# Adaptive-norm block with attention and routed experts: GpSimd's expert gathers and scatters unrolled, without copies of the index columns

## The diff under test

The two helpers on GpSimd no longer copy a column of `token_i` or `pair_i` into a small buffer before the DMA; the DMA takes its indices from the column itself. The loop `Fori` over pairs of tiles becomes straight code for all 71 tiles, so every wait is on a constant. The order of gathers and scatters is the same. `apart` computes a register value and adds a wait where its argument is a loop register, and does nothing for constants.

```diff
--- before.py
+++ after.py
@@ -199,8 +199,6 @@
         pair_sum = sb("pair_sum", [P, 1, E], BF16)
         token_i = sb("token_i", [P, MAX_TILES], I32)
         pair_i = sb("pair_i", [P, MAX_TILES], I32)
-        token_now = [sb(f"token_now{i}", [P, 1], I32) for i in range(2)]
-        pair_now = [sb(f"pair_now{i}", [P, 1], I32) for i in range(2)]
         expert_i = sb("expert_i", [P, MAX_TILES], I32)
         gap = sb("gap", [P, TILES])
         gap_exp = sb("gap_exp", [P, TILES])
@@ -301,8 +299,6 @@
         s_lane_hot = sem("lane_hot")
         s_slot_mm = sem("slot_mm")
         s_slots_known = sem("slots_known")
-        s_token_now = sem("token_now")
-        s_pair_now = sem("pair_now")
         s_experts_in = sem("experts_in")
         s_tile_in = [sem(f"tile_in{i}") for i in range(2)]
         s_x_mm = sem("x_mm")
@@ -594,25 +590,16 @@
 
             def gather(j, par):
 
-                if not (isinstance(j, int) and j < 2):
-                    apart(pool, j - 1)
-                    pool.wait_ge(s_x_mm, j - 1)
-                pool.tensor_copy(token_now[par][:, :], token_i[:, bass.ds(j, 1)]).then_inc(s_token_now, 1)
-                apart(pool, j + 1)
-                pool.wait_ge(s_token_now, j + 1)
+                pool.wait_ge(s_x_mm, met(j - 1))
                 pool.indirect_dma_start(out=x_tile[:, par, :], out_offset=None, in_=h2_scr,
-                                        in_offset=bass.IndirectOffsetOnAxis(ap=token_now[par][:, 0:1], axis=0))\
+                                        in_offset=bass.IndirectOffsetOnAxis(ap=token_i[:, j:j + 1], axis=0))\
                     .then_inc(s_tile_in[par], 16)
 
             def scatter(j, par):
 
-                apart(pool, j + 1)
                 pool.wait_ge(s_y_out, j + 1)
-                pool.tensor_copy(pair_now[par][:, :], pair_i[:, bass.ds(j, 1)]).then_inc(s_pair_now, 1)
-                apart(pool, j + 1)
-                pool.wait_ge(s_pair_now, j + 1)
                 pool.indirect_dma_start(out=y_scr, in_=y_sb[:, par, :], in_offset=None,
-                                        out_offset=bass.IndirectOffsetOnAxis(ap=pair_now[par][:, 0:1], axis=0))\
+                                        out_offset=bass.IndirectOffsetOnAxis(ap=pair_i[:, j:j + 1], axis=0))\
                     .then_inc(s_y_stored[par], 16)
 
             AHEAD = 4
@@ -621,12 +608,9 @@
             gather(AHEAD, 0)
             pool.wait_ge(s_slots_known, 2)
             scatter(0, 0)
-            with pool.Fori(0, (MAX_TILES - AHEAD) // 2) as i:
-                gather(2 * i + 1 + AHEAD, 1)
-                scatter(2 * i + 1, 1)
-                gather(2 * i + 2 + AHEAD, 0)
-                scatter(2 * i + 2, 0)
-            for j in range(MAX_TILES - AHEAD, MAX_TILES):
+            for j in range(1, MAX_TILES):
+                if j + AHEAD < MAX_TILES:
+                    gather(j + AHEAD, j % 2)
                 scatter(j, j % 2)
```

## What the kernel has to compute

```python
mod = (silu(c) @ wmod).reshape(B, 6, 1, -1)
sa, ca, ga, sb, cb, gb = ...
h = layernorm(x) * (1 + ca) + sa
x = x + ga * attention(h, Wq, Wk, Wv, Wo)          # causal, 16 heads of 8
h = layernorm(x) * (1 + cb) + sb
# experts: D = 128, F = 512, E = 8, TOPK = 2
weights, selected = top_k(h @ gate_kernel, 2); weights = softmax(weights)
rows = h of each (token, choice), sorted by expert
y = (silu(rows @ w0[e]) * (rows @ w1[e])) @ wo[e]
x = x + gb * sum over the two choices of (unsorted y * weight)
```

## Where the time went without the edit

| | us |
|---|---|
| median of 3 runs | 778.43 (776.56 to 780.45) |
| the profiled execution | 779.58, span 777.7 |
| PE busy | 640.5 (82%) |
| DVE busy | 435.5 (56%) |
| ACT busy | 352.3 (45%) |
| POOL (GpSimd) busy | 306.9 (39%) |

### Profiler output for the unedited kernel

How to read it: one execution, slowest core, us unless ns; L and a number is a source line. 1 busy time by engine, 2 the same in 40 slices (tenths; PEclk the granted TensorE clock), 3 DMA queues, 4 the chain that set the end, 5 groups by cost and what they waited for, 6 DMA issues and landing times.

```text
span 777.7 us, 16147 instructions
## 1 busy us (share of the span) xinstructions
PE 640.5 (82%) x4356; PEld 348.7 (45%) x4357; DVE 435.5 (56%) x1721; ACT 352.3 (45%) x820; POOL 306.9 (39%) x533
## 2 busy tenths in 40 slices
PE   3367999999989999999998169999998998979820
PEld 1123455455444454454444146555555555545510
DVE  5475879788767887878866633322222222222227
ACT  1024666666646665666664024333333333333332
POOL 4231233323333232332120115655556665555635
PEclk9998999999989999999999569999999999999965
DMA  7626043340503406042000640111111111101156
GB/s 258 155 68 142 5 104 77 76 106 24 144 19 77 103 23 144 16 108 73 3 16 2 217 131 30 33 34 34 34 34 31 34 34 34 34 27 34 34 152 186
DMA packets 38395, 56.10 MB, mean 72 GB/s; under 512 B 6984, under 2 KB 30536, under 8 KB 37056
## 3 DMA queue, kind: packets, MB, share of 16 engines
q1 hardware_dynamic: 33792, 46.05, 22.6%
q0 software_dynamic: 4544, 9.32, 4.0%
HBM read 39.79 MB, written 15.16 MB: 71 GB/s over the span
## 4 chain that ended last, share of the span: by engine, by line
PE 46%; issue 17%; POOL 16%; DMA 9%; DVE 6%; ACT 3%; POOLq 2%; SPq 0%; ACTq 0%; DVEq 0%
PE pv_ps L1181 11%; PE t_ps L1167 11%; PE s_ps L1153 8%; POOL work L603 7%; POOL y_scr L614 4%; DMA rep<-max_t 4%; DMA work<-h_scr,token_now 3%; PE t_ps L1169 3%; PE misc_ps L1123 2%; PE pv_ps L1229 2%; POOL token_now L600 2%; POOL pair_now L611 2%; DVE rep L1095 1%; PE misc_ps L1208 1%; PE misc_ps L1277 1%
## 5 line engine op out<-in xcount | busy, mean ns | idle before, releaser
L928 DVE CUSTOM_DVE_ANT_0 masked_s<-s_ps,mask_s 128x256 bf16<-128x256 f32 (+3 forms) x512 | 227.0, 487 | 79.3 <-PE s_ps L1153 73.9
L673 ACT ACTIVATE work<-t_ps 128x512 f32<-128x512 f32 (+2 forms) x384 | 197.6, 529 | 131.9 <-PE t_ps L1169 131.1
L1167 PE MATMUL t_ps<-rep 75*128 75x256 bf16 (+3 forms) x512 | 143.4, 306 | 17.5 <-DMA rep<-max_t 8.1
L1153 PE MATMUL s_ps<-rep 72*128 72x256 bf16 (+3 forms) x512 | 135.7, 311 | 13.1 <-issue 10.6
L1071 DVE COPY work<-misc_ps 128x256 f32<-128x256 f32 x71 | 30.1, 424 | 168.5 <-PE pv_ps L1335 168.5
L1169 PE MATMUL t_ps<-mask_t,ident_b 128*128 128x128 bf16 x512 | 103.4, 221 | 0.0
L1167 PEld LDWEIGHTS t_ps<-rep 75*128 75x128 bf16 x512 | 49.1, 98 | 104.6 <-ACT work L673 71.3
L1181 PE MATMUL pv_ps<-work,v_aug 128*9 128x512 f32 (+3 forms) x1024 | 94.5, 442 | 0.0
L614 POOL DMA_INDIRECT y_scr<-work,pair_now x71 | 70.7, 996 | 56.3 <-POOL pair_now L611 52.0
L603 POOL DMA_INDIRECT work<-h_scr,token_now x71 | 70.3, 991 | 53.5 <-POOL token_now L600 52.7
L1343 PE MATMUL s_ps<-rep,work 128*128 x568 | 81.1, 286 | 0.6 <-DVE work L1071 0.6
(11 more groups left out here) (176 smaller groups left out, 801.5 us busy)
## 6 DMA issues: line engine op xcount, KB each, us to landing
rep<-q_scr SPq DMA_DIRECT2D x21, 384.0 KB
rep<-k_scr SPq DMA_DIRECT2D x7, 1152.0 KB
rep<-in_L_ffn_w SPq DMA_DIRECT2D x2, 2048.0 KB, 11.7
rep<-y_scr SPq DMA_DIRECT2D x16, 256.0 KB, 5.3
q_scr<-split_area SPq DMA_DIRECT2D x24, 128.0 KB, 2.4
k_scr<-split_area SPq DMA_DIRECT2D x24, 128.0 KB, 8.2
mod_rows<-mod_scr SPq DMA_DIRECT2D x1, 2944.0 KB, 9.3
h_scr<-h SPq DMA_DIRECT2D x8, 256.0 KB, 2.4
```

The lines of the kernel that those rows point to most:

```text
L673: act.activation(probs[:, slot, heads[0]:heads[-1] + 1, KT_AT[kt]:KT_AT[kt] + KT_W[kt]], t_ps[u % T_BANKS][:, 0, 0:len(heads) * KT_W[kt]] ...
L928: ins = dve.tensor_tensor_reduce(masked_s[:, u % S_BANKS, i * w:(i + 1) * w], s_ps[u % S_BANKS][:, 0, i * w:(i + 1) * w], mask_s[:, SEQ - ...
L1153: ins = pe.matmul(at, q_rep[par][0:PROD, hd, qt * P:(qt + 1) * P], k_rep[par][0:PROD, hd, 0:w], start=True, stop=True)
L1167: pe.matmul(at, k_rep[par][0:ROWS, hd, kt * P:(kt + 1) * P], q_rep[par][0:ROWS, hd, kt * P:SEQ], start=True, stop=True)
```

## On the chip

Run time went down by 6.2%.

The changed kernel took 729.87 us (median of 4 runs, 727.24 to 734.51) against 778.51 us before: ratio 0.9379, 95% interval 0.9346 to 0.9413, so 48.6 us or 6.2% less.

What follows compares the result with a forecast made beforehand. The prediction took GpSimd to bound the expert stage before the change and TensorE after it: 64 x (3.99 - 3.2) = 50 us off, 2 us given back, so 730 us, with 723 to 742 us in 8 cases of 10.

Steps and rivals of the forecast that it cites:

- GpSimd bounded the expert stage, and TensorE waited for it: Expert stage, 71 tiles: GpSimd needs 3.96 us a tile; TensorE's transposes, 3.16 us apart early, come 3.99 us apart.
- 1.98 us from gather to scatter: GpSimd in the expert stage before the change: 1.98 us from gather to scatter, so 2 x 1.98 = 3.96 us a tile.
- TensorE then sets 3.2 us a tile: Expert stage after the change: TensorE becomes the bound at 3.2 us a tile, a little over 3.16 for its loop's turns.
- 50 us off: Expert stage: 64 tiles going from 3.99 to 3.2 us each save 50 us.
- gave 2 back for stalls and for a lower clock: Allowance of 2 us against the saving, for stalls and what a busier TensorE may lose in clock.
- GpSimd would need at most 2.56 us a tile: GpSimd in the expert stage after the change: at most 2 x (1.0 + 0.28) = 2.56 us a tile, below TensorE's 3.16.
- The 0.28 us: Distance on GpSimd in straight code with a copy, read from the profile before and used as the distance after the change.
- Straight code might stall on being fetched: Strongest way to no gain: one 3.5 us fetch stall every four or five tiles eats the 50 us, leaving about 778 us.
- The stall of 3.5 us in the kernel before: One 3.5 us stall for issue in the scatters' row of the profile, cited for the risk that straight code must be fetched.
- The distance ahead of a DMA was put down to a copy, register work and waits together: GpSimd, expert stage: each indirect DMA stands 0.78 to 0.79 us behind the last, for column copy, register work and waits.

## Afterwards

### Why the prediction was right

The forecast was 730 us (723 to 742) and the kernel took 729.87 us, against 778.51 before. The steps, one by one:

- **GpSimd bounded the expert stage, and TensorE waited for it.** Right. Before, each of the two DMAs of a tile took 1.0 us and started 0.98 us behind the end of the last one (a copy of 0.20 us and 0.78 us behind it), 3.96 us a tile, and TensorE's transposes waited for the gather. After, no transpose of the steady part waits for a gather, GpSimd waits 0.90 us for a transpose, and TensorE is busy for 39.72 of 40 us. The forecast took the 0.78 us for the whole distance between two DMAs and left the copy out of it, but its 1.98 us from gather to scatter came from start times and was right.
- **TensorE then sets 3.2 us a tile.** Right in kind and a little low: 64 tiles took 3.24 us each, with 3.57 us in every sixth, at the turn of TensorE's loop. From the seventh transpose on, 64 x (3.99 - 3.24) = 48 us came off. The forecast took 50 us off and gave 2 back for stalls and for a lower clock. Neither cost anything: the granted clock was 1.00 in the steady part with the busier TensorE too. The 2 us stood in for the 64 x 0.04 = 2.6 us by which TensorE's tile was put too low, so that the sum comes within 0.2 us of the median is luck; single executions lay 7 us apart.
- **GpSimd would need at most 2.56 us a tile.** This bound held: a gather and a scatter took 604.98 - 602.68 = 2.30 us from start to end, with 0.34 us of waiting between them. Its working did not hold. The 0.28 us came from straight code with a copy and left out the copy of 0.20 us itself; with copies in straight code a tile took GpSimd 2.93 us. Both lie under 3.24, so the sum was not touched.
- **Straight code might stall on being fetched.** It did not: the scatters of the steady part had 2.2 us of idle time for issue, in two pieces, and GpSimd had time to spare for both. The stall of 3.5 us in the kernel before, on which this way to no gain was built, is no sign of it either. One pause of 1.8 to 3.5 us stands ahead of the scatter of the 55th tile in all seven kernels, in the loop and in straight code alike. What it is stays open.
- **The distance ahead of a DMA was put down to a copy, register work and waits together.** The forecast did not tell these apart, and needed not to, since the change takes all of them away. The register work was not the price: the loop's register instructions took about 0.2 us, and the distance was the same 0.78 us without them.

**The main cause.** The wait on the copy was an instruction of its own in GpSimd's queue, because each DMA of the loop had two things to wait for, its copy and an event long past: next to every wait on a register's value the kernel set a wait on the loaded weights. A DMA behind such a separate wait starts 0.78 us after the copy's end, a DMA that carries the wait itself 0.28 us after it. The 0.5 us came twice in each tile and held GpSimd at 3.96 us a tile, above TensorE's 3.24. What shows it is straight code with copies and constant waits: 730.3 us (0.934 of the kernel before) where the DMA waited for the copy alone, 780.3 us (1.002) where one more wait, long met, stood beside it, with the distance back at 0.78 us and the tile at 3.96 us. With the wait on a register's value added in the same way it was 779.3 us, no more than with the constant.

**Neither the copies nor the loop cost anything alone.** The loop without copies took 730.4 us, and straight code with copies 730.3 us. Each brings all of the 48.6 us within the noise, since each brings GpSimd under TensorE's 3.24 us; the other half of the change then brings nothing more. One reservation: the loop without copies took its indices from one fixed column for each buffer in place of column j, and the last stage read other rows in place of the scattered ones, so it shows the time of waits and register work and not that of a column found through a register. Above TensorE's time for a tile GpSimd's time counts: with two copies in a row ahead of each DMA a tile took 3.44 us and the kernel 742.3 us.

In the Trainium skill, Perfetto Trace Analysis, section "DMA Instruction — SWDGE (GPSIMD)", the queue decodes such a DMA, pushes it into a wait queue, where it waits for its semaphores, and is then free to decode the next instruction. The cheap case, 0.28 us, fits that: the DMA could be decoded while the copy ran. That a separate wait keeps the DMA from being decoded until it passes is a guess. The runs show the 0.5 us and what brings it, but not what the queue does within it: the trace has only 0.52 to 0.74 us of "issue" there.

### What to carry to other kernels

Count the waits on each instruction of a dependent chain on GpSimd: let a DMA that follows a copy wait for that copy alone. Put another wait ahead of the copy, as the straight kernel with copies (730.3 us) does with the wait for a transpose, or drop it where it is long met. Where one engine's time for a turn of the loop stands above another's, a change pays until they are level and not further; here 3.99 - 3.24 = 0.75 us a tile could be had, and each of two edits (no copies, or no loop and with it no second wait) takes all of it. When a change joins two edits, run each alone: the sum of what each brings alone was here twice the gain.

### What the runs showed of the hardware

- An indirect DMA of 128 rows kept GpSimd 0.97 to 1.00 us. Where GpSimd had to catch up, a gather and a scatter without copies took it 2.57 us from one scatter's start to the next (in the loop without copies). In the changed kernel a gather landed 2.5 us after its issue (median).
- A DMA that itself carries the wait on the preceding copy started 0.27 to 0.28 us after that copy's end; where the wait was an instruction of its own, 0.78 to 0.79 us. Whether the value was a constant or in a register made no difference.
- A copy that waits for the copy before it started only 0.05 to 0.06 us behind it. The 0.27 us belongs to the DMA, and is not the price of any wait between two instructions of GpSimd.
- A wait that had been met hundreds of microseconds earlier cost 50 us in all (780.3 against 730.3 us), through the form that it gave to the wait beside it.
- TensorE ran at 1.00 of its clock (2.4 GHz) in the steady stage, with 39.72 of 40 us busy as well as with 36.46.
